# Results of expert tiles stored straight to rows of token and choice, three batches' final sums in the last stage, part-wise stores and late weights

## The diff under test

A tile's 128 result rows are no longer stored in slot order and gathered again. An indirect store writes each row of a tile to the row of its token and choice in out_rows; unused slots go to rows of their own. Plain loads then bring the two choices back. The finish of batches 0, 1 and 2 runs in ten steps beside the last two batches' expert tiles; that of batch 3 stays at the end, over all eight token tiles. The bf16 parts of the softmax queries and keys are stored one by one as they become ready, the last key part aside, and the first two groups' queries are loaded ahead of it. The weights are copied and loaded in the first attention stage and split in the second linear stage. The place and tile steps of routing move from slots 13 and 14 to 7 and 8, and in later batches GpSimd makes all four remainders of the parts instead of two.

```diff
+SPLIT_AT = [0, 1, 2, 4, 5, 6, 8, 9, 10, 12, 13, 14, 16, 17, 19, 21]
-SPLIT_AT = (2, 4)
...
-ROUTE_AT = {L_PICK: 1, L_PICK2: 2, L_COUNT: 3, L_PLACE: 13, L_TILE: 14, L_LANE: 15, L_OWNER: 16, L_INDEX: 17, L_MAP: 18}
+ROUTE_AT = {L_PICK: 1, L_PICK2: 2, L_COUNT: 3, L_PLACE: 7, L_TILE: 8, L_LANE: 14, L_OWNER: 15, L_INDEX: 17, L_MAP: 18}
...
-E_TURN, E_OT, E_WO, E_STATS, E_AGG, E_RSA, E_RSB, E_NRM, E_NT, E_X1 = 0, 1, 2, 3, 4, 4, 5, 6, 7, 13
+E_TURN, E_OT, E_WO, E_STATS, E_AGG, E_RSA, E_RSB, E_NRM, E_NT, E_X1 = 0, 1, 2, 3, 4, 4, 5, 6, 7, 14
...
-A_GATHER = (4, 5, 6, 7, 16, 17, 18, 19)
 A_SLOTS = tuple(range(26, 34))
-A_FINAL = (13, 22, 23, 24, 25, 26, 27)
+A_LAST = 4
+LAST_SLOTS = TILES + 2
+FINISH_STEPS = 10
+FINISH_AT = [15 + FINISH_STEPS * b for b in range(B - 1)]
+LAST_GATHER = 15
...
+        out_rows = [nc.dram_tensor(f"out_rows_{i}", (P + 2 * T + TILES * P, D), F32).ap() for i in range(B)]
...
+        FREE = [by_tile(KS_ROWS[:, i * T:(i + 1) * T]) for i in range(8)]
+        FINISH = [FREE[0:3], FREE[3:6], [X1[:, :, :]] + FREE[6:8], [SUM[:, :, :], HROWS, NRM]]
...
+            def store_soft_parts(b, n):
+                wait_then(part1_done, b * 4 + n + 1)
+                store_part(n, 0, SOFT_PARTS[n], soft_stored[n])
+                wait_then(part2_done, b * 4 + n + 1)
+                store_part(n, 1, SOFT_PARTS[n], soft_stored[n])
+                wait_then(parts_ready, b * 8 + 4 + n + 1)
+                store_part(n, 2, SOFT_PARTS[n], soft_stored[n])
...
+            def load_out(b):
+                acc, rows = FINISH[b][0], FINISH[b][1:]
+                for i in range(2):
+                    wait_then(y_stored[i], 16 * (b + 1) * Y_TILES[i])
+                for m in (range(1) if b < B - 1 else range(2)):
+                    at, n = (0, T) if b < B - 1 else (m * HALF, HALF)
+                    if b < B - 1:
+                        sp.dma_start(acc.rearrange("p t d -> p (t d)"), sum_rows[b]).then_inc(out_loaded[b], 16)
+                    for choice in range(2):
+                        r = P + choice * T + at
+                        sp.dma_start(rows[choice][:, at // P:(at + n) // P, :],
+                                     out_rows[b][r:r + n, :].rearrange("(t p) d -> p t d", p=P)).then_inc(out_loaded[b + m], 16)
             def softmax_inputs(b):
-                store_parts(b, 1)
-                load_stacks(b, 1, lambda g: (lpv_done, (b + 1) * CHUNKS))
+                store_soft_parts(b, 0)
+                store_soft_parts(b, 1)
+                store_soft_parts(b, 2)
+                wait_then(lpv_done, (b + 1) * CHUNKS)
+                for n in range(2):
+                    wait_then(soft_stored[n], PART_SUM * (b + 1))
+                load_q(0)
+                store_soft_parts(b, 3)
+                load_q(1)
+                for n in range(2, 4):
+                    wait_then(soft_stored[n], PART_SUM * (b + 1))
+                load_k(0)
+                load_k(1)
+                for g in range(2, G):
+                    load_q(g)
+                    load_k(g)
                 load_max(b, 0)
             def attend(b):
-                if b >= 2:
-                    wait_then(sum_stored, 16 * b)
-                    wait_then(index_ready, b)
-                    load_sum(b - 2, SUM[:, :, :])
+                if not b:
+                    for m, w in enumerate((wg, wu)):
+                        sp.dma_start(weight_cols[m], w.rearrange("e d h -> d e h")).then_inc(weights_copied, 16)
                 for g in range(1, G):
                     load_max(b, g)
-                if b >= 2:
-                    store(b - 2, SUM)
+                    if not b and g < 3:
+                        wait_then(weights_copied, 32)
+                        sp.dma_start(STAGE[g - 1].rearrange("p (e h) -> p e h", h=HID),
+                                     weight_cols[g - 1]).then_inc(staged[g - 1], 16)
+                if not b:
+                    sp.dma_start(WD[:, :, :], wd.rearrange("e (t p) d -> p (e t) d", p=P)).then_inc(down_loaded, 16)
...
+            wait_then(piece_full, B * G * NPC)
+            wait_then(pv_done, B * ATT)
+            wait_then(sum_stored, 16 * (B - 1))
+            load_out(0)
+            store_rows(B - 1)
+            load_out(1)
+            store(0)
             wait_then(sum_ready, B)
-            load_sum(B - 2, X1[:, :, :])
-            store_rows(B - 1)
-            store(B - 2, X1)
+            load_out(2)
+            store(1)
+            store(2)
+            load_out(3)
...
-            pe.wait_ge(weights_split, 2 * E)
-            pe.wait_ge(down_loaded, 16)
             for b in range(B - 1):
                 attend(b, True)
                 linear(b + 1, True)
+                if b == 1:
+                    pe.wait_ge(weights_split, 2 * E)
+                    pe.wait_ge(down_loaded, 16)
                 between(b)
...
-                if i == 3 or s == TILES - 1:
-                    if g == 0 and b > 1:
-                        for m in range(2):
-                            act.wait_ge(gathered[m], 16 * NT * (b - 1))
-                    act.wait_ge(y_copied, b * TILES + s + 1)
-                    act.dma_start(slot_out[b % 2].rearrange("(i p) d -> p i d", p=P)[:, 4 * g:4 * g + i + 1, :],
-                                  YOUT[:, g % 2, 0:i + 1, :]).then_inc(y_stored[g % 2], 16)
...
-                for n in (2, 3):
-                    rest(b + 1, n)
+                for n in range(SLOTS):
+                    if E_ROPE + 1 <= n < E_ROPE + 5:
+                        rest(b + 1, n - E_ROPE - 1)
+                    if b and 0 <= n - E_TILE - 2 < TILES:
+                        scatter(b - 1, n - E_TILE - 2)
+            def last_experts():
+                loaded = 0
+                for m in range(2 * LAST_SLOTS):
+                    s = m % LAST_SLOTS - 2
+                    if s >= 0:
+                        scatter(B - 2 + m // LAST_SLOTS, s)
+                    if m >= LAST_GATHER and loaded < TILES:
+                        load_slots(B - 1, range(loaded, min(loaded + 2, TILES)))
+                        loaded += 2
+            def scatter(b, s):
+                pool.wait_ge(y_copied, b * TILES + s + 1)
+                pool.indirect_dma_start(
+                    out_rows[b], bass.IndirectOffsetOnAxis(ap=SCATTER[:, b % 2, s:s + 1], axis=0),
+                    YOUT[:, s // 4 % 2, s % 4, :], None).then_inc(y_stored[s // 4 % 2], 16)
...
-            def gather(b, t):
-                if t == 0:
-                    for slot in range(2):
-                        pool.wait_ge(y_stored[slot], 16 * (b + 1) * (GROUPS // 2))
-                    if b == B - 1:
-                        pool.wait_ge(combined, b)
-                for choice, dst in enumerate((HROWS, NRM)):
-                    at = choice * NT + t
-                    pool.indirect_dma_start(
-                        dst[:, t, :], None, slot_out[b % 2],
-                        bass.IndirectOffsetOnAxis(ap=DEST[:, b % 2, at:at + 1], axis=0)).then_inc(gathered[t // 4], 16)
...
-                    if b >= 2 and at in A_GATHER:
-                        gather(b - 2, A_GATHER.index(at))
                     if 0 < b < B - 1 and at in A_SLOTS:
                         load_slots(b - 1, [A_SLOTS.index(at)])
-            def stage_weights(e):
-                if e >= 4:
-                    pool.wait_ge(weights_split, e - 3)
-                pool.dma_start(STAGE[:, e % 4, 0:HID], (wg if e < E else wu)[e % E]).then_inc(staged[e % 4], 16)
+                    if b == B - 1 and A_LAST <= at < A_LAST + TILES:
+                        load_slots(B - 2, [at - A_LAST])
             pool.memset(QS[:, :, :], 0.0)
             pool.memset(KS[:, :, :], 0.0)
             pool.drain().then_inc(setup_done, 1)
-            for e in range(4):
-                stage_weights(e)
             linear(0)
-            for e in range(4, 2 * E):
-                stage_weights(e)
             for b in range(B - 1):
                 attend(b)
                 linear(b + 1)
                 if b:
                     load_slots(b - 1, range(8, TILES))
                 between(b)
-            load_slots(B - 2, range(TILES))
             attend(B - 1)
-            load_slots(B - 1, range(TILES))
-            for b in (B - 2, B - 1):
-                for t in range(NT):
-                    gather(b, t)
+            last_experts()
...
-                if E_ROPE + 1 <= n < E_ROPE + 5 and (first or n < E_ROPE + 3):
+                if E_ROPE + 1 <= n < E_ROPE + 5 and first:
...
-                    if b >= 2 and at in A_FINAL:
-                        step = A_FINAL.index(at)
-                        finish(b - 2, max(step - 1, 0), range(4 * step, 4 * step + 4) if step < 2 else range(NT), SUM)
...
+                    upper, row, unused, low = (SCRATCHES[b == B - 1][:, 920 + i * TILES:920 + (i + 1) * TILES] for i in range(4))
                     dve.wait_ge(index_full, b + 1)
```

(128 more changed lines are left out.)

114 lines of the change are left out of this document (50 added, 64 removed).

## The program it belongs to

```python
x = layernorm(x + linear_attention(x))         # 16 heads of 8, phi = elu + 1, running sums over tokens
# the ffn part, 16 heads of 8:
h = x + softmax_attention(rmsnorm(x, g1))      # causal, with rotary embedding of q and k
n = rmsnorm(h, g2)
top_w, top_i = top_k(softmax(n @ w_router), 2) # 8 experts, the two weights made to sum to 1
moe = sum over the 2 choices of top_w * (silu(n @ wg[i]) * (n @ wu[i])) @ wd[i]   # hidden 384
out = layernorm(x + (h + moe))
```

## Where the time went without the edit

| | |
|---|---|
| median of 3 executions | 1300.8 us (1299.52 to 1303.74) |
| profiled execution, its own time / its span | 1304.34 us / 1302.6 us |
| PE busy (TensorE matmuls) | 1024.2 us, 79% |
| DVE busy (VectorE) | 832.2 us, 64% |
| ACT busy (ScalarE) | 588.2 us, 45% |
| POOL busy (GpSimd) | 385.5 us, 30% |

### One profiled run, no edit

The page is one execution under the profiler, slowest core; times in us unless marked ns, Lnnn a source line. Parts: engine busy times, 40 slices in busy tenths (PEclk is TensorE's granted clock), DMA queues, the critical chain, the costliest instruction groups (busy, mean ns, idle before and its releaser), DMA issues. The chain is left out here.

```text
span 1302.6 us, 24555 instructions
## 1 busy us (share of the span) xinstructions
PE 1024.2 (79%) x8488; PEld 582.2 (45%) x8488; DVE 832.2 (64%) x1930; ACT 588.2 (45%) x984; POOL 385.5 (30%) x576
## 2 busy tenths in 40 slices
PE   3674279998954799989978987989988987897880
PEld 1452123334621243347765332357774332297880
DVE  7526588874467788643768788654668887045345
ACT  1242016576510255665532554755442644745550
POOL 7250001123400013345200433346125441203704
PEclk7596589999976899999999999989988999989995
DMA  3531510015005000251242100351254000011312
GB/s 101 158 93 52 123 37 3 3 40 145 19 25 121 18 3 11 60 134 32 45 120 46 51 19 13 82 123 36 53 131 86 20 18 2 18 46 44 85 34 65
DMA packets 67710, 75.38 MB, mean 58 GB/s; under 512 B 12662, under 2 KB 49270, under 8 KB 67590
## 3 DMA queue, kind: packets, MB, share of 16 engines
q1 hardware_dynamic: 49414, 54.40, 16.8%
q0 software_dynamic: 6016, 13.38, 4.6%
q10 hardware_dynamic: 12160, 6.03, 1.6%
HBM read 49.00 MB, written 24.77 MB: 57 GB/s over the span
## 5 line engine op out<-in xcount | busy, mean ns | idle before, releaser
L974 ACT ACTIVATE WORK<-PS 128x1024 f32<-128x1024 f32 (+3 forms) x384 | 292.7, 813 | 330.6 <-PE PS L718 329.6
L1382 DVE TENSOR_REDUCE MXP<-PS 128x1 f32<-128x512 f32 (+3 forms) x608 | 361.4, 654 | 80.1 <-PE PS L664 40.9
L1073 POOL TENSOR_SCALAR_AFFINE_SELECT WORK<-WORK 128x256 f32<-128x256 f32 (+1 forms) x384 | 191.6, 506 | 603.1 <-ACT WORK L974 514.1
L661 PE MATMUL PS<-KS,QS 128*128 128x512 bf16 (+3 forms) x768 | 239.2, 349 | 91.0 <-DVE MXP L1382 48.5
L718 PE MATMUL PS<-QS,KS 128*128 128x512 bf16 (+3 forms) x768 | 183.3, 335 | 9.0 <-ACT WORK L974 5.7
L661 PEld LDWEIGHTS PS<-KS,QS 128*128 128x128 bf16 x768 | 76.3, 100 | 241.4 <-DVE MXP L1382 169.0
L735 PE MATMUL PS<-WORK,VS 128*9 128x512 f32 (+3 forms) x1536 | 161.0, 491 | 6.9 <-POOL WORK L1073 6.1
L718 PEld LDWEIGHTS PS<-QS,KS 128*128 128x128 bf16 x768 | 65.5, 99 | 92.1 <-ACT WORK L974 45.5
L664 PE MATMUL PS<-CSTB 128*128 128x128 bf16 x512 | 104.4, 231 | 0.0
L939 ACT COPY WORK<-PS 128x512 f32<-128x512 f32 x128 | 74.3, 589 | 64.2 <-PE PS L549 64.0
L1618 DVE TENSOR_TENSOR WORK<-WORK,PS 128x384 f32<-128x384 f32 x92 | 50.6, 550 | 72.6 <-ACT WORK L1022 39.1
(11 more groups left out here) (209 smaller groups left out, 1431.4 us busy)
## 6 DMA issues: line engine op xcount, KB each, us to landing
q_parts<-PARTS SPq DMA_DIRECT2D x48, 128.0 KB, 2.4
QS<-q_parts SPq DMA_DIRECT2D x64, 96.0 KB
KS<-k_parts SPq DMA_DIRECT2D x64, 96.0 KB
slot_out<-WORK ACTq DMA_DIRECT2D x20, 256.0 KB
QS<-q_parts SPq DMA_DIRECT2D x64, 64.0 KB
KS<-k_parts SPq DMA_DIRECT2D x64, 64.0 KB
k_parts<-PARTS SPq DMA_DIRECT2D x24, 128.0 KB, 2.4
XT<-in_x_cols SPq DMA_DIRECT2D x4, 512.0 KB, 3.7
```

The source lines that it names most:

```text
L661: last = nc.tensor.matmul(PS[:, bank, m * n:(m + 1) * n], QS[:, 2 * g + j // 2, tile(qt)], KS[:, 4 * g + j, k0:k0 + n], start=True, stop=n ...
L974: nc.scalar.activation(probs[:, at % 2, 2 * pair:2 * pair + 2, 0:n], PS[:, 2 * pair:2 * pair + 2, 0:n], ACT.Exp, scale=SCALE).then_inc(exp ...
L1073: pool.affine_select(out=v, in_=v, compare_op=ALU.is_ge, fill=0.0, base=0, pattern=[[0, heads], [1, P]], channel_multiplier=-1).then_inc(d ...
L1382: nc.vector.tensor_reduce(MXP[:, slot, heads[0]:heads[0] + len(heads), qt], src, AX.X, ALU.max).then_inc(ring_read, 1)
```

## Expected

Expert stages keep TensorE nearly always busy, so time is to be had where it idles: two preparations and the end. Gains less losses, 19 + 8 + 4 + 13 + 4 - 3 - 3 = 42 us, gave 1259 us, range 1246 to 1273.

## On the chip

The kernel now needs 4.7% less time.

The changed kernel takes 1240.9 us (median of 4, 1235.8 to 1243.5) against 1302.3 us before in the same comparison: a ratio of 0.953, 95% interval 0.949 to 0.956, or 61 us less. The forecast was 1259 us, with 1246 as its lower bound.

What follows compares the result with a forecast made beforehand.

Steps and rivals of the forecast that it cites:

- the removed finish steps: Two later attention stages: they lose VectorE's finish steps, 4 us won, listed among the smaller terms.
- First preparation: TensorE waits 28.2 us for KS; without splits, X later and stores part by part, about 19 us won.
- Second preparation: TensorE starts KS 15.8 us late; place and tile steps in a VectorE gap, earlier query loads: about 8 us won.
- The two later preparations: Third and fourth preparation: experts fill most of the wait, so 4 us won together.
- The end: Behind the last tile: a scatter and plain loads replace 16 serial gathers; end near 1290, about 13 us won.
- Second linear stage: Sixteen weight splits of about 1.1 us enter it, where VectorE has gaps: 3 us lost.
- Last expert tiles: Three batches' finishes of 11 us each beside 2.05 us tiles; only steps over 1.5 us hurt: 3 us lost.
- The forecast's way to a slower kernel: 92 scatters each delay an expert tile 0.5 us (46), splits add 17.6 us: 1317 us; slower given 0.02.

## Afterwards

### Why the prediction was wrong

The kernel gained 61 us where 42 were forecast. Its largest gain, 26.7 us, came from the attention of batches 2 and 3. This term alone, forecast at 4 us, is off by more than the 19 us between the two sums. The misses of the other terms cancel to within 4 us, and that is luck.

- **Main cause of the outcome, and the step that failed: VectorE limits the attention of batches 2 and 3, and the change takes a finish out of each.** The step that failed is a term of the sum: the forecast gave the removed finish steps 4 us over both, with no working, though it put one finish at 11 us of VectorE's work. It looked for time only where TensorE stands idle, in two preparations and at the end. But in batch 2's attention up to the last row-maximum piece, VectorE and TensorE were each busy 84% of the time (78.2 of 93.5 us): TensorE fills banks, VectorE reduces them, and TensorE waited 12.9 us for banks not yet read (3.1 us in the changed kernel). With 11.8 us less of VectorE's work that stretch fell from 93.5 to 79.8 us, in batch 3 from 93.9 to 80.5 us. With the work of the finish put back alone, its result unused, the stretches were 95.2 and 95.8 us again and the kernel took 1265.8 us. With the 32 gathers of GpSimd put back alone it took 1234.7 us: they were not the cause.
- **First preparation: forecast 19 us, measured 18.0.** The forecast said that twelve weight splits and the scaling of X delay the last key part, and that part-wise stores help. The first half is right: with that work put back in front of the part, 11.3 us returned. The second is hardly so: with stores and loads in the old form and VectorE's new order, the preparation took 81.6 us, not longer than the 83.6 us of the changed kernel, and the path from ScalarE's last cast to TensorE's start took 11.8 us against 10.5 to 11.2. With VectorE's old work and the new stores that path took 23.5 us, where the kernel before had 27.7. Whether the stores make these 4.2 us, so that they count while something else holds the last part back, was not tested.
- **Second preparation: forecast 8 us, measured 8.3.** Old stores alone gave back 2.1 us, the old order alone 1.4, both 4.0, and the remainders on VectorE 0.3 more. The size came out, but only half of it is traced to what the forecast named. The other 4.0 us weren't isolated: 1.5 of the 8.3 us lie ahead of ScalarE's last cast and 2.0 behind TensorE's first piece. The normalized rows are now handed to TensorE in two halves, which was not tried by itself.
- **The two later preparations: forecast 4 us, measured 10.8.** Under-sized, as the forecast took the expert tiles to cover the wait. Here VectorE has both the tiles and the parts. Two remainders (subtractions of 128x512 that leave the rest of a bf16 part) moved to GpSimd are worth 5.0 us over both stages (3.2 and 1.8), though GpSimd takes 1.16 us for one and VectorE 0.69 us; the stores and the order are worth 2.8 us together (1.6 and 1.2). The figures of the fourth preparation are weak, as it varies by 2.8 us between runs that leave it alone. The Trainium skill, "GPSIMD Engine Reference", section "Engine selection", advises VectorE for elementwise work, GpSimd being about twice as slow with two inputs. The durations agree roughly (1.7 times), and the slower engine still won in the third preparation, where VectorE had the expert tiles as well. 3.0 us remain unassigned.
- **The end: forecast 13 us, measured 14.2.** The reason was right: 16 gathers of 1.25 us one after another behind the last tile are replaced by one scatter and 1 MB of plain loads. The sums started 6.7 us after the last tile's copy.
- **Second linear stage: forecast a loss of 3 us, measured 6.6.** The splits (15.9 us more VectorE work) delay the normalized rows: TensorE waits 7.8 us for them in the changed kernel, 0.2 before. This was read from the traces and not tested by a run.
- **Attention of batches 0 and 1: forecast no change, measured a loss of 2.9 us.** Its cause stays open. A part may be spread: with VectorE's old order put back in the first preparation alone, the two took 248.4 us, against 248.9 before and 251.8 in the changed kernel.
- **Last expert tiles: forecast a loss of 3 us through finishes beside the tiles, measured 9.0 through something else.** Without the finishes the stage still took 134.8 of 137.3 us, which is within its spread of 133.9 to 137.3 us. With one gather per tile in place of two on GpSimd it took 128.6 us, the old time being 128.3. Two gathers and a scatter need 3.84 us of GpSimd for a tile of 2.05 us; the scatters fall behind, and ScalarE once waits 6.5 us for a buffer. The forecast's way to a slower kernel, each scatter delaying its tile, did not come true: with the queue thinned, the stage is back within 0.3 us of its old time.

The misses on the gain's side (23 us in the later attentions, 7 in the later preparations, 1 each at the end and in the first stage) outweigh those on the other (6 in the last tiles, 4 in the second linear stage, 3 in the early attentions, 1 in the first preparation).

### What to carry to other kernels

Before pricing work that leaves an engine, cut its stage where that engine's own stream ends and look at who waits for it there. A busy share is not enough: VectorE's was 84% before and 83% after, and TensorE's before was 84% as well; the 12.9 us of waits for VectorE, and 3.1 after, told them apart. When two things delay the same transfer, undoing either one may show little: the old stores cost the path to the second preparation's first piece 0.9 us, the old order 1.5, and both 4.0. Measure them alone and together. And count an engine's DMA issues per unit of the loop: with two buffers of four tiles each behind it, a queue that is slower than the loop shows no wait at all until the buffers run out.

### What the runs showed that was not expected

- The finish work costs more than its busy time. Put back, 12.4 and 13.0 us of VectorE's busy time made the stretches 15.4 and 15.3 us longer. The granted clock of TensorE in these stretches was 0.96 and 0.95 with it and 0.99 without. In batch 2's stretch TensorE was busy 80.3 us with the finish work put back (578 matmuls) and 75.8 us with only the gathers put back (579). Drains between the finish's short instructions and the lower clock may both have a part in it; the runs do not separate them.
- 32 indirect gathers on GpSimd beside attention cost about 1 us, while GpSimd's 40 causal masks in batch 2's stretch take 0.41 us each, as without them. The issue of an indirect DMA held GpSimd for 0.94 to 1.04 us in nearly every case, plus 0.30 us, gather or scatter alike. It cost time beside the last expert tiles, where GpSimd had no gap left, and next to none in attention, where it had.
